# The gate-up product on GpSimd, the narrow column chunk first, and an early group norm

**Profile.** How to read it: one execution, slowest core, us unless ns; L and a number is a source line. 1 busy time by engine, 2 the same in 40 slices (tenths; PEclk the granted TensorE clock), 3 DMA queues, 4 the chain that set the end, 5 groups by cost and what they waited for, 6 DMA issues and landing times.

```text
span 1101.5 us, 10423 instructions; the slowest of 8 cores (1084.3 to 1101.5 us)
## 1 busy us (share of the span) xinstructions
PE 728.0 (66%) x3205; PEld 327.4 (30%) x3266; DVE 876.0 (80%) x710; ACT 622.3 (56%) x517; POOL 90.4 (8%) x141
## 2 busy tenths in 40 slices
PE   0000338777777600786987777778778885999997
PEld 0000113333333200332433333333333354344443
DVE  3898999999999998996699999999999998122222
ACT  6875977888888858765544555544455554011001
POOL 2100000000000000010000000000000101111110
PEclk9999979888888955898989999999989998899999
DMA  9995003333330299999365555556554444976771
GB/s 206 213 240 145 19 1 29 29 29 29 30 29 1 67 224 237 259 281 248 96 144 143 125 140 137 133 135 143 144 129 129 132 94 109 288 253 245 250 249 71
DMA packets 206311, 154.41 MB, mean 140 GB/s; under 512 B 178336, under 2 KB 178336, under 8 KB 206256
## 3 DMA queue, kind: packets, MB, share of 16 engines
q1 hardware_dynamic: 167840, 101.47, 36.9%
q0 software_dynamic: 38416, 52.27, 19.6%
HBM read 88.17 MB, written 32.51 MB: 110 GB/s over the span
## 4 chain that ended last, share of the span: by engine, by line
DVE 45%; PE 20%; issue 16%; ACT 7%; DMA 6%; SPq 4%; DVEq 1%; ACTq 0%; POOL 0%; POOLq 0%
PE P L1001 14%; DVE QO L931 8%; DVE AM L909 8%; DVE XB L904 4%; DMA s_d<-sE 4%; SPq L755 4%; DVE RA L921 3%; PE P L818 3%; DVE At L563 2%; PE P L436 2%; DVE am L347 2%; PE P L798 2%; DVE mC L370 1%; DVE kmax L313 1%; DVE Bt L536 1%
## 5 line engine op out<-in xcount | busy, mean ns | idle before, releaser
L818 PE MATMUL P<-wT,xqT 128*128 128x512 bf16 (+1 forms) x1510 | 326.4, 375 | 75.3 <-DVE XB L904 73.9
L818 PEld LDWEIGHTS P<-wT,xqT 128*128 128x128 bf16 x1536 | 152.4, 101 | 249.4 <-issue 112.6
L827 ACT ACTIVATE XB<-XB,big 128x2048 f32<-128x2048 uint16 (+2 forms) x58 | 111.0, 1914 | 195.3 <-DVE XB L923 195.2
L436 PE MATMUL P<-mix_k,wk 128*128 128x512 bf16 x249 | 72.4, 456 | 171.2 <-DVE mix_k L374 126.2
L1001 PE MATMUL P<-wdT,hqT 128*128 128x512 bf16 x689 | 153.9, 384 | 16.0 <-DMA hqT<-hqT_d 15.2
L909 DVE TENSOR_REDUCE AM<-XB 128x128 f32<-128x2048 f32 (+2 forms) x58 | 126.1, 2174 | 11.6 <-DVE XB L904 7.5
L931 DVE SCALAR_TENSOR_TENSOR QO<-QU,SA 128x2048 bf16<-128x2048 bf16 (+2 forms) x58 | 126.1, 2175 | 7.4 <-ACT QU L832 7.4
L923 DVE SCALAR_TENSOR_TENSOR XB<-XB,RA 128x2048 f32<-128x2048 f32 (+2 forms) x58 | 126.6, 2182 | 6.1
L832 ACT ACTIVATE QU<-XB,nbig 128x2048 uint16<-128x2048 f32 (+2 forms) x58 | 111.0, 1914 | 8.4
L1020 DVE TENSOR_TENSOR YO<-FS,sL 128x1024 f32<-128x1024 f32 x16 | 19.6, 1226 | 120.0 <-ACT FS L1012 101.8
L798 PE MATMUL P<-woS,nrm 128*128 128x512 bf16 x251 | 61.5, 405 | 60.7 <-ACT nrm L836 46.9
(11 more groups left out here) (113 smaller groups left out, 831.9 us busy)
## 6 DMA issues: line engine op xcount, KB each, us to landing
XB<-wg SPq DMA_DIRECT2D x22, 512.0 KB, 4.3
XB<-wu SPq DMA_DIRECT2D x22, 512.0 KB, 4.9
hqT_d<-HT POOLq DMA_DIRECT2D x44, 256.0 KB, 2.9
hqT<-hqT_d SPq DMA_DIRECT2D x12, 704.0 KB, 4.8
xt<-x SPq DMA_DIRECT2D x16, 512.0 KB, 9.7
s_d<-sE POOLq DMA_DIRECT2D x16, 512.0 KB, 7.2
XB<-wd SPq DMA_DIRECT2D x16, 512.0 KB, 4.6
xL<-x SPq DMA_DIRECT2D x16, 512.0 KB, 5.4
```

The lines of the kernel that those rows point to most:

```text
L436: last = pe.matmul(ps[:, p_off + 512 * q:p_off + 512 * (q + 1)], wch[w][c % 2][:, 128 * j:128 * (j + 1)], mix[w][:, S * j + t_off + 512 * ...
L818: last = pe.matmul(ps[:, 1024 * g + w * a:1024 * g + w * (a + 1)], xqT[:, S * j + 128 * (ti + a):S * j + 128 * (ti + a + 1)], wT[n % 3][:, ...
L827: act.activation(XB[q % 4][:, 0:NW[q]], XB[q % 4][:, :].bitcast(U16)[:, 1:2 * NW[q]:2], AF.Identity, bias=big[:, 0:1], scale=UP).then_inc( ...
```

**Timings so far.**

- time, median of 3: 1097.72 us (1097.15 to 1100.21)
- profiled execution: time, span: 1102.52 us, 1101.5 us
- spans of the 8 cores: 1084.3 to 1101.5 us
- busy in the span: TensorE, VectorE, ScalarE, GpSimd: 728.0, 876.0, 622.3, 90.4 us
- busy from 700 to 800 us: TensorE, VectorE, ScalarE, GpSimd: 77.81, 95.14, 51.16, 7.16 us
- busy from 420 to 440 us: TensorE, VectorE: 0.00, 15.31 us
- busy from 930 to 960 us: TensorE, VectorE: 21.16, 6.28 us

**Task.**

```python
xn = layernorm(x)
# s: time mixing with the shifted token, three products, a recurrent scan
r, k, v = xr @ W_r.T, xk @ W_k.T, xv @ W_v.T
rwkv = sigmoid(r) * wkv_scan(k, v)                  # scan over the 2048 tokens
normed = group_norm(rwkv, over=(tokens, head_dim)) * gamma + beta
s = normed @ W_o.T
# g: a gated network with every operand quantised to FP4 in blocks of 16
gate, up = q4(xn) @ q4(w_gate).T, q4(xn) @ q4(w_up).T   # 1024 -> 2816
h = silu(gate) * up
g = silu(q4(h) @ q4(w_down).T)                      # 2816 -> 1024
out = x + s * g
```

**Modification.** The product of silu(gate) and up moves from VectorE to GpSimd, with both operands in SBUF; ScalarE copies up out of PSUM into US, which takes the place of sE. GpSimd's store of a unit's turned h follows three units later. The narrow chunk comes first, with 20 weight tiles and 8 down tiles in the 14 leading jobs, and hqT is loaded early after other units. The group norm is done in two parts, for 6 of the 8 chunks in the scan's last chunk and for the last two behind it. The quantised tokens are turned through a second DRAM buffer during the scan, so that the later load is a plain one. ScalarE runs one Exp at the start.

```diff
-CHUNKS = [(512 * n, 512) for n in range(5)] + [(2560, 256)]
+CHUNKS = [(0, 256)] + [(256 + 512 * n, 512) for n in range(5)]
...
+    PARTS = [(0, NCh - 2), (NCh - 2, NCh)]
+    def head_sums(part):
+        c0, c1 = PARTS[part]
+        vec.wait_ge(rw_squared, 2 * c1)
...
+    def normed(part, c):
+        act.wait_ge(bia_ready, part + 1)
+        act.wait_ge(rw_squared, 2 * (c + 1))
+        act.activation(nrm[:, S * c:S * (c + 1)], nrm[:, S * c:S * (c + 1)], AF.Identity,
+                       bias=bia[:, c:c + 1], scale=scl[:, c:c + 1]).then_inc(nrm_ready, 1)
...
+        for c in range(3):
+            normed(0, c)
         squares(NH - 2)
+        for c in range(3, NCh - 2):
+            normed(0, c)
         squares(NH - 1)
...
+    def sp_S():
...
+        def turn(i):
+            if i >= 2:
+                sp.wait_ge(xqT_out[i % 2], 16 * (i // 2))
+            sp.dma_start(xqs[i % 2][:, :].rearrange("p (j t) -> p j t", j=NCh),
+                         xq_d.ap()[128 * i:128 * (i + 1), :], transpose=True).then_inc(xq_turned[i % 2], 16)
...
+    US = sE
+    LEAD = 20
-    rights = dtiles[4:13] + wtiles[LEAD:] + dtiles[13:]
+    rights = dtiles[8:12] + wtiles[LEAD:] + dtiles[12:]
-    JOBS += [(dtiles[0], dtiles[1]), (dtiles[2], dtiles[3])]
+    JOBS += [(dtiles[i], dtiles[i + 1]) for i in range(0, 8, 2)]
...
-        sp.dma_start(xqT[:, :].rearrange("p (j t) -> p j t", j=NCh), xq_d.ap(), transpose=True).then_inc(xqT_in, 16)
+        sp.dma_start(xqT[:, :].rearrange("p (i d) -> p i d", i=NT),
+                     xqT_d.ap().rearrange("i p d -> p i d")).then_inc(xqT_in, 16)
...
+        for u in range(NU):
             q = q_of_unit[u]
+            pool.wait_ge(silu_ready, u + 1)
+            pool.wait_ge(up_ready, u + 1)
+            pool.wait_ge(rounded, q - 3)
+            pool.tensor_tensor(XB[q % 4][:, 0:1024], GS[u % 2][:, :], US[u % 2][:, :],
+                               OP.mult).then_inc(h_ready, 1)
+            if u >= 3:
+                store_h(u - 3)
+        for u in range(NU - 3, NU):
+            store_h(u)
...
+        if n == 5 and ti in (2, 4):
+            pool.wait_ge(gateup_done, last_unit[2 + ti // 2] + 1)
+            load_h(pool, ti - 2, hq_early)
+            load_h(pool, ti - 1, hq_early)
...
             if u >= 2:
                 pe.wait_ge(silu_ready, u - 1)
-                pe.wait_ge(h_ready, u - 1)
+                pe.wait_ge(up_ready, u - 1)
...
             act.activation(GS[u % 2][:, :], PS[(u + 1) % 2][:, 0:1024], AF.Silu).then_inc(silu_ready, 1)
+            act.copy(US[u % 2][:, :], PS[(u + 1) % 2][:, 1024:2048]).then_inc(up_ready, 1)
...
             if u is not None:
-                vec.wait_ge(silu_ready, u + 1)
-                if q >= 4:
-                    vec.wait_ge(rounded, q - 3)
-                vec.tensor_mul(XB[q % 4][:, 0:1024], GS[u % 2][:, :],
-                               PS[(u + 1) % 2][:, 1024:2048]).then_inc(h_ready, 1)
                 vec.wait_ge(h_ready, u + 1)
```

More of the change, by code:

```diff
@@ L67, in build_nc @@
     xq_d = dram("xq_d", [S, D], BF16, "Internal")
+    xqT_d = dram("xqT_d", [NT, 128, D], BF16, "Internal")
     s_d = dram("s_d", [S, D], F32, "Internal")
@@ L148, in build_nc @@
     kmax = sb("kmax", [128, NCh]); kbia = sb("kbia", [128, NCh])
+    gst = sb("gst", [128, 2 * NCh]); gme = sb("gme", [128, 2 * NCh])
+    gms = sb("gms", [128, NCh]); gva = sb("gva", [128, NCh])
+    gln = sb("gln", [128, NCh]); grs = sb("grs", [128, NCh]); gmb = sb("gmb", [128, NCh])
     base_y = nc.sbuf_base
@@ L160, in build_nc @@
     end_w = nc.sbuf_base
+    xqs = [sb(f"xqs{b}", [128, D], BF16) for b in range(2)]
     XW = S + OFF
@@ L179, in build_nc @@
     rA = [sb(f"rA{b}", [128, 128]) for b in range(2)]
+    warm = sb("warm", [128, 1])
     st1 = sb("st1", [128, NT]); st2 = sb("st2", [128, NT])
@@ L186, in build_nc @@
     x_sum = sem("x_sum")
+    warm_done = sem("warm_done")
     mean_ready = sem("mean_ready")
@@ L232, in build_nc @@
     zero_set = sem("zero_set")
+    xq_turned = [sem("xq_turned0"), sem("xq_turned1")]
+    xqT_out = [sem("xqT_out0"), sem("xqT_out1")]
     NH = 2 * NCh
+    gst_ready = sem("gst_ready")
+    heads_summed = sem("heads_summed")
+    gme_ready = sem("gme_ready")
+    gms_ready = sem("gms_ready")
+    gva_ready = sem("gva_ready")
+    gln_ready = sem("gln_ready")
+    grs_ready = sem("grs_ready")
+    scl_ready = sem("scl_ready")
+    gmb_ready = sem("gmb_ready")
+    bia_ready = sem("bia_ready")
+    nrm_ready = sem("nrm_ready")
     def sp_R():
@@ L288, in act_R @@
         act.wait_ge(const_set, 8)
+        act.activation(warm[:, :], ones1[:, :], AF.Exp).then_inc(warm_done, 1)
         stats(0)
@@ L316, in maxima @@
                           OP.add).then_inc(kbia_ready, 1)
+    PARTS = [(0, NCh - 2), (NCh - 2, NCh)]
+    def head_sums(part):
+        c0, c1 = PARTS[part]
+        vec.wait_ge(rw_squared, 2 * c1)
+        vec.tensor_add(gst[:, 2 * c0:c0 + c1], bass.AP(rsum, 2 * c0, [[2 * NCh, 128], [2, c1 - c0]]),
+                       bass.AP(rsum, 2 * c0 + 1, [[2 * NCh, 128], [2, c1 - c0]])).then_inc(gst_ready, 1)
+        vec.tensor_add(gst[:, c0 + c1:2 * c1], bass.AP(rsq, 2 * c0, [[2 * NCh, 128], [2, c1 - c0]]),
+                       bass.AP(rsq, 2 * c0 + 1, [[2 * NCh, 128], [2, c1 - c0]])).then_inc(gst_ready, 1)
@@ new lines, in head_moments @@
+    def head_moments(part, ps):
+        c0, c1 = PARTS[part]
+        w = c1 - c0
+        vec.wait_ge(heads_summed, part + 1)
+        vec.tensor_scalar(gme[:, 2 * c0:2 * c1], ps[:, 0:2 * w], 1.0 / NEL, None, OP.mult).then_inc(gme_ready, 1)
+        vec.wait_ge(gme_ready, part + 1)
+        vec.tensor_mul(gms[:, c0:c1], gme[:, 2 * c0:2 * c0 + w], gme[:, 2 * c0:2 * c0 + w]).then_inc(gms_ready, 1)
+        vec.wait_ge(gms_ready, part + 1)
+        vec.tensor_sub(gva[:, c0:c1], gme[:, 2 * c0 + w:2 * c1], gms[:, c0:c1]).then_inc(gva_ready, 1)
@@ new lines, in head_scales, with head_rstd @@
+    def head_scales(part):
+        c0, c1 = PARTS[part]
+        vec.wait_ge(grs_ready, part + 1)
+        vec.tensor_mul(scl[:, c0:c1], grs[:, c0:c1], lng[:, c0:c1]).then_inc(scl_ready, 1)
+        vec.wait_ge(scl_ready, part + 1)
+        vec.tensor_mul(gmb[:, c0:c1], gme[:, 2 * c0:c0 + c1], scl[:, c0:c1]).then_inc(gmb_ready, 1)
+        vec.wait_ge(gmb_ready, part + 1)
+        vec.tensor_sub(bia[:, c0:c1], lnb[:, c0:c1], gmb[:, c0:c1]).then_inc(bia_ready, 1)
+    def head_rstd(part):
+        c0, c1 = PARTS[part]
+        act.wait_ge(gva_ready, part + 1)
+        act.activation(gln[:, c0:c1], gva[:, c0:c1], AF.Ln, bias=lneps[:, 0:1]).then_inc(gln_ready, 1)
+        act.wait_ge(gln_ready, part + 1)
+        act.activation(grs[:, c0:c1], gln[:, c0:c1], AF.Exp, scale=-0.5).then_inc(grs_ready, 1)
@@ new lines, in normed, with head_product @@
+    def normed(part, c):
[3 more added lines that the diff above has]
+                       bias=bia[:, c:c + 1], scale=scl[:, c:c + 1]).then_inc(nrm_ready, 1)
+    def head_product(part, ps):
+        c0, c1 = PARTS[part]
+        pe.wait_ge(gst_ready, 2 * (part + 1))
+        pe.matmul(ps[:, 0:2 * (c1 - c0)], blk[:, :], gst[:, 2 * c0:2 * c1], start=True,
+                  stop=True).then_inc(heads_summed, 1)
@@ L456, in pe_S @@
             pe.wait_ge(y_ready, 2 * (c + 1))
+            if c == NCh - 1:
+                head_product(0, P0)
+                pe.wait_ge(gme_ready, 1)
             product("r", c, P0, 0, 0, 4).then_inc(r_done, 1)
@@ L511, in act_S @@
             shares(2 * c)
+            if c == NCh - 1:
+                head_rstd(0)
             sigmoids(c)
@@ L587, in vec_S @@
             if h == 0:
+                if c == NCh - 1:
+                    head_sums(0)
                 decays(n + 1)
+                if c == NCh - 1:
+                    head_moments(0, P0)
                 numerators(n)
                 alphas(n + 1)
+                if c == NCh - 1:
+                    head_scales(0)
             else:
@@ L598, in vec_S @@
                 alphas(n + 1)
+    def sp_S():
+        for b in range(2):
+            sp.wait_ge(xq_out[b], 16 * (NP // 2))
+        def turn(i):
[3 more added lines that the diff above has]
+                         xq_d.ap()[128 * i:128 * (i + 1), :], transpose=True).then_inc(xq_turned[i % 2], 16)
+        turn(0)
+        for i in range(NT):
+            if i + 1 < NT:
+                turn(i + 1)
+            sp.wait_ge(xq_turned[i % 2], 16 * (i // 2 + 1))
+            sp.dma_start(xqT_d.ap()[i, :, :], xqs[i % 2][:, :]).then_inc(xqT_out[i % 2], 16)
     sp_R(); act_R(); vec_R(); pool_R()
-    pool_S(); pe_S(); act_S(); vec_S()
+    pool_S(); pe_S(); act_S(); vec_S(); sp_S()
     nc.sbuf_base = base0
@@ L659, in landed @@
             eng.wait_ge(q_out[i % 3], outs(i))
[L661 to L671, removed]
     wo_in = sem("wo_in")
@@ L679, in build_nc @@
     silu_ready = sem("silu_ready")
+    up_ready = sem("up_ready")
     h_ready = sem("h_ready")
@@ L753, in sp_G @@
         for b in range(2):
```

(52 more changed lines are left out.)

**Predicted.** VectorE was taken to set the pace from about 560 to 930 us. The forecast was 1098 - 30 (smaller gains outside the units) - 8 (units, after collisions) = 1060 us, range 1020 to 1096 us.

**Effect.** New time over old: 1.016, so slower.

The changed kernel takes 1116.28 us (median of 4, 1112.58 to 1124.22) where the kernel before took 1098.97 us beside it: a ratio of 1.016, 95% interval 1.0124 to 1.0195. It is slower, by about 17 us. The profiled execution took 1116.44 us with a span of 1115.4 us; granted TensorE clocks of the cores were 0.87 to 0.91. In the experiments further on some medians contain runs in which half of the chip's cores had a lower granted clock; their ratios leave those out.

What follows compares the result with a forecast made beforehand.

Steps and rivals of the forecast that it cites:

- 8 us gained: The 44 units: with a collision in every second unit or so, 9.4 us a unit against 9.58, nearly nothing gained.
- the smaller gains: Outside the units: VectorE's waits of 11.4 and 5.8 us and most of TensorE's 15.2 us for hqT go; together about 30 us.
- the limit and the removed time: In the units VectorE sets the pace at 9.58 us; taking the product, 1.39 us with hand-over, off it leaves 8.2 us.
- 61 us counted for the 44 units: In the units: 1.39 us saved on VectorE in each of 44, without collisions; near 1010 us in all, chance about 0.2.
- a collision in every second unit or so: In the units: GpSimd's product meets VectorE's scaling or product pass, each costing some 2.4 us; 9.4 us a unit.
- The way to slower: In the units: a collision in every one, 44 us lost against 30 gained, 1112 us; slower in all had chance 0.10.
- price per collision: In the units: GpSimd's product takes about twice VectorE's 1.22 us and cannot run beside its passes, some 2.4 us each.

**Why the prediction was wrong.**

The prediction was 1060 us, in a range of 1020 to 1096 us, with a chance of 0.86 for faster; measured were 1116.28 us, 1.6% slower (1.24% to 1.95%). The change put the product of silu(gate) and up on GpSimd while VectorE's quantising passes run, and the main cause of the loss is that the two engines collide in nearly every unit, at 43 of the 44 products: the units take 429.7 us where they took 402.7 us. Of the 56 us between forecast and measurement some 35 lie there (27 us lost, where 8 us gained had been counted) and some 14 in the smaller gains (about 16 us net, where 30 had been counted).

- **What was right: the limit and the removed time.** VectorE sets the pace of the units, and without the product a unit can run in about 8.2 us. With the same GpSimd product started under VectorE's block-max reduction, a unit took 8.27 us and the kernel 0.946 of the time before (0.938 to 0.954). Of the 61 us counted for the 44 units, 47 us were gained in that kernel (402.7 to 355.3 us).

- **The step that failed: "a collision in every second unit or so".** The prediction had GpSimd collide with VectorE's two large passes alone, the scaling pass and the product pass that multiplies the scales back, and so in every second unit: 9.4 us a unit. Measured were 10.17 us, a mean over two units of 20.34 us. For the large passes it came out so: in one unit GpSimd becomes ready inside VectorE's scaling pass, waits for its end and goes ahead of the product pass, which took 4.45 us in place of 2.28 us, and 21 product passes were lengthened like that. But in the unit after it GpSimd starts during the reduction, and the small scale instruction behind the reduction is held up: 2.04 us in place of 0.23 us, until 0.09 us after GpSimd's end. That happened 21 times too, and the prediction did not count this instruction. So nearly every unit pays about 2 us, the one on the pass and the next on the small instruction, and saves 1.39 us. Over the kernel VectorE's product passes grew by 45.5 us and the scale instructions by 38 us, 84 us against 61 us saved.

- **That the product is the cause is shown both ways.** With the product back on VectorE and the rest of the change kept, the units took 402.7 us as before and the kernel 0.997 of the time before (0.993 to 1.001). With the product alone moved in the old kernel, the units took 430.7 us and the kernel 1.025 (1.019 to 1.032).

- **What collides.** The reduction, one operand in SBUF, ran at 2.28 us with GpSimd's product beside it. A pass with two operands in SBUF and GpSimd's product never ran side by side without one of them waiting. Two GpSimd fills, which read nothing, ran inside such a pass with no loss on either side (0.99 us and 2.29 us). The Trainium skill (SBUF — State Buffer, "Who interferes with whom") says just this of instructions with two SBUF inputs and of reductions, and that the second to issue fully blocks; the trace agrees, with 4.45 us. No run changed the number of a VectorE pass's operands alone. The Trainium skill, in the same section, lists VectorE's copy, cast and tensor_scalar among those that may take a two-port mode and then contend; the scale instruction is a tensor_scalar, and the 2.04 us agree with that. In the kernel before, undisturbed, it took 0.195 us for 64 columns and 0.227 us for 128, an estimate of 0.5 ns a column, where the reduction took 1.22 us for 1024 columns and 2.28 us for 2048, 1.04 ns a column: so it runs at a faster pace than the large passes. No run changed that pace, so it is argued and not shown that such a mode is why the scale instruction waits.

- **The smaller gains: the sum was 30 us, the net about 16 us.** They were to be the waits ahead of the first units, 17 us, and most of TensorE's wait for hqT, some 13 us. The leading weight jobs became only 5.9 us shorter: the 11.4 us wait is gone, but the wait for ScalarE's rounding passes stayed (6.6 us for 5.8 us), and 5.4 us came in behind the scan, on squares that stand behind the early normalisations. The tail became 18.4 us shorter (166.0 to 147.6): TensorE's wait for its first rows fell from 15.24 to 3.78 us, and the down projection, which takes 162.7 us to the end in both kernels, began 15 us ahead of VectorE's last pass and not 3 us behind it. With the product back on VectorE the tail was only 10.0 us shorter than before, so 8.4 of the 18.4 us came with the slowed units and not with the new order; without them the smaller gains are worth some 7 us. The term that was left out is the scan: all four kernels with the two-part group norm took 297 to 298 us there, the two without it 289.0 us. Its first part puts VectorE's head sums and moments ahead of TensorE's last r product (4.6 and 3.2 us of waiting), so ScalarE waits 7.7 us for that product and VectorE 2.4 and 4.4 us for ScalarE. The four kernels also turn the tokens during the scan, but those transfers were issued from 115 to 180 us, and the loss lies in the scan's last chunk alone (35.3 us for 27.1 us), which ends at 407 us.

- **The way to slower was named and held too unlikely.** The prediction gave a collision in every unit 1112 us, near the measured time, but all of slower a chance of 0.10. Its price per collision, 2.4 us, was near the measured 1.8 and 2.2 us; how often was wrong. That its 1112 us lies so near is in part luck, since the 30 us of smaller gains in it were too many as well. It asked whether the large passes meet GpSimd and left the 0.23 us instruction out; that instruction could lose eight times its own length because a wait does not scale with the one who waits.

**What to carry to other kernels.**

Before work goes to GpSimd beside a busy VectorE, go through every VectorE instruction in the loop, the smallest too, and ask which of them cannot run beside a GpSimd instruction that reads SBUF; then ask at which point of the loop GpSimd becomes ready, since a chain of fixed lengths makes the same collision come back each time. Give such work a start of its own, under an instruction with one SBUF operand that is about as long: here that, with ScalarE's copy one unit earlier, made 0.946 of the time before out of 1.016. A loss of this kind shows in no list of VectorE's waits; look for the same instruction at two lengths.

**What the hardware showed that was not expected.**

- A VectorE instruction of 0.23 us on 128x128 float32 was held up to 2.04 us by a GpSimd product under way, in every second unit.
- A GpSimd product that was ready inside a VectorE pass went ahead of the next pass, though that pass was ready too: GpSimd ended at 719.22, 2.22 us after the end of the first pass, and the second took 4.45 us.
- GpSimd's product of two 128x1024 float32 operands took 2.34 us where nothing held it up. The Trainium skill (GPSIMD Engine Reference, "Elementwise — side-by-side cycle accounting") has 4497 ns for an add of 2048 elements, which gives an estimate of 2.25 us for half as many; the trace is near it.
